# The dense head of a recommender tower: fp32 products replaced by fp32r products of split values

### Which function is being tuned?

```python
    z = _L0_rec_ref(e, L0_rec_W0, L0_rec_W1, L0_rec_W2, L0_rec_b0, L0_rec_b1, L0_rec_b2)
    z = z.reshape(z.shape[0], -1)                    # (2048, 256)
    h = jnp.concatenate([z, dense_ctx], axis=1)      # (2048, 272)
    h = jnp.maximum(h @ W_top1 + b_top1, 0.0)        # (2048, 512)
    h = jnp.maximum(h @ W_top2 + b_top2, 0.0)        # (2048, 256)
    y = h @ W_top3                                   # (2048, 1)
```

### What does the change do?

Layers one and two of the head no longer multiply fp32 values. Each operand is split into an fp32r value (hi, a rounding copy on ScalarE) and the rest (lo, a difference on VectorE), and three fp32r products are added. The 16 dense rows are placed three times, at partitions 0, 32 and 64 of a 96-row operand, with zeros between them, so that their three products are one pass. ScalarE now reads all four banks of layer one, twice each (raw and rounded), and VectorE takes the differences. GpSimd clears the 96-row area. The loads of the weights are in another order, and the dense rows and their weights are loaded three times. Layer three is as before. Its core:

```diff
-        h1 = x_copy[:, 1, 0:2 * M1, :].rearrange("p (a m) n -> p a m n", a=2)
-        h2 = prod[:, 0:2, :, :]
-        y_sb = prod[0:1, 2:4, :, :].rearrange("p a b n -> p (a b) n")
+        prod_flat = prod[:, :, :, :].rearrange("p a b n -> p (a b n)")
+        dense_raw = prod_flat[0:D_ROWS, 0:BATCH]
+        wd_raw = prod_flat[0:D_ROWS, BATCH:BATCH + H1]
+        wt1_raw = prod_flat[:, BATCH + 2 * H1:BATCH + 4 * H1]
+        wt2_raw = emb_rep[:, :, :].rearrange("p d f -> p (d f)")[:, 0:M1 * H2]
         shift_flat = x_shift[:, :, :].rearrange("p k n -> p (k n)")
-        wt1_z = shift_flat[:, 0:2 * H1].rearrange("p (k n) -> p k n", k=2)
-        wt1_d = shift_flat[0:DENSE, 2 * H1:3 * H1]
-        dense_sb = shift_flat[0:DENSE, 3 * H1:3 * H1 + BATCH]
-        wt2_sb = emb_rep[:, :, :].rearrange("p d f -> p (d f)")[:, 0:M1 * H2].rearrange("p (k n) -> p k n", k=M1)
+        wt1_hi = shift_flat[:, 0:2 * H1]
+        wt1_lo = shift_flat[:, 2 * H1:4 * H1]
+        wd_parts = shift_flat[0:D_ROWS, 4 * H1:5 * H1]
+        dense_parts = shift_flat[0:D_ROWS, 5 * H1:5 * H1 + 2 * COLS].rearrange("p (a n) -> p a n", a=2)
+        w_hi_flat = w_hi[:, :, :, :].rearrange("p a b c -> p (a b c)")
+        w_lo_flat = w_lo[:, :, :, :].rearrange("p a b c -> p (a b c)")
+        wt2_hi = w_hi_flat[:, M1 * COLS:M1 * COLS + M1 * H2]
+        wt2_lo = w_lo_flat[:, M1 * COLS:M1 * COLS + M1 * H2]
+        h1_hi = [d_hi[:, :, :], w_hi_flat[:, 0:M1 * COLS].rearrange("p (m n) -> p m n", m=M1)]
+        h1_lo = [d_lo[:, :, :], w_lo_flat[:, 0:M1 * COLS].rearrange("p (m n) -> p m n", m=M1)]
+        h1_raw = prod[:, SLOTS[0]:SLOTS[0] + 2, :, :].rearrange("p a b n -> p (a b) n")
+        h2 = prod[:, SLOTS[0] + 2:SLOTS[0] + 4, :, :]
+        y_sb = prod[0:1, SLOTS[0] + 4:SLOTS[0] + 6, :, :].rearrange("p a b n -> p (a b) n")
...
-            wait_multiplied(sp, 0, BLOCKS - 1, SLOTS[0] - 1)
             sp.wait_ge(transposed, BLOCKS)
-            sp.dma_start(wt1_z, wt1[0:2 * P, :].rearrange("(k p) n -> p k n", p=P)).then_inc(mlp_w_loaded, 16)
-            sp.dma_start(wt1_d, wt1[2 * P:2 * P + DENSE, :]).then_inc(mlp_w_loaded, 16)
-            sp.dma_start(wt2_sb, wt2.rearrange("(k p) n -> p k n", p=P)).then_inc(mlp_w_loaded, 16)
-            sp.dma_start(dense_sb, dense_t).then_inc(mlp_w_loaded, 16)
+            sp.dma_start(wt2_raw.rearrange("p (k n) -> p k n", k=M1),
+                         wt2.rearrange("(k p) n -> p k n", p=P)).then_inc(mlp_w_loaded, 16)
+            wait_contracted(sp, 0, BLOCKS - 1, SLOTS[0] - 1)
+            sp.dma_start(wt1_raw.rearrange("p (k n) -> p k n", k=2),
+                         wt1[0:2 * P, :].rearrange("(k p) n -> p k n", p=P)).then_inc(mlp_w_loaded, 16)
+            sp.wait_ge(rows_cleared, 1)
+            for q in range(3):
+                rows = slice(q * GB, q * GB + DENSE)
+                sp.dma_start(wd_raw[rows, :], wt1[2 * P:2 * P + DENSE, :]).then_inc(mlp_w_loaded, 16)
+                sp.dma_start(dense_raw[rows, :], dense_t).then_inc(mlp_w_loaded, 16)
...
+            wait_contracted(pool, 0, BLOCKS - 1, SLOTS[0] - 1)
+            nc.gpsimd.memset(prod_flat[0:D_ROWS, 0:BATCH + H1], 0.0).then_inc(rows_cleared, 1)
...
-            read_direct(2, BLOCKS - 1, BLOCKS - 1)
-
-
-            act.wait_ge(mlp_w_loaded, 16 * 7)
+
+            def round_inputs(c):
+
+                act.wait_ge(z_loaded if c < CHUNKS - 1 else last_z_loaded, 32)
+                nc.scalar.activation(p_hi[:, c, :, :], z_all[:, :, c, :], ACT.Copy).then_inc(z_hi_ready, 1)
+                if c >= 2:
+                    act.wait_ge(mlp1_done, M1 * (c - 1))
+                nc.scalar.activation(dense_parts[:, c % 2, :], dense_raw[:, c * COLS:(c + 1) * COLS],
+                                     ACT.Copy).then_inc(dense_hi_ready, 1)
             def read_h1(c):
-                for i in range(0, M1, 2):
+                for i in range(M1):
+                    bank = hid[i // NG][:, i % NG, :]
                     act.wait_ge(mlp1_done, M1 * c + i + 1)
+                    if c >= 1:
+                        act.wait_ge(h1_lo_ready, M1 * (c - 1) + i + 1)
+                    nc.scalar.activation(h1_raw[:, i, :], bank, ACT.Relu,
+                                         bias=bt1_sb[:, i:i + 1]).then_inc(h1_raw_ready, 1)
                     if c >= 2:
                         act.wait_ge(mlp2_done, M2 * (c - 1))
-                    nc.scalar.activation(h1[:, c % 2, i, :], hid[i // NG][:, i % NG, :], ACT.Relu,
-                                         bias=bt1_sb[:, i:i + 1]).then_inc(h1_ready, 1)
+                    nc.scalar.activation(h1_hi[c % 2][:, i, :], bank, ACT.Relu,
+                                         bias=bt1_sb[:, i:i + 1]).then_inc(h1_hi_ready, 1)
+
+            act.wait_ge(mlp_w_loaded, 16 * MLP_LOADS)
+
+            wait_multiplied(act, 0, BLOCKS - 1, SLOTS[0] - 1)
+            nc.scalar.activation(wt1_hi, wt1_raw, ACT.Copy).then_inc(mlp_w_hi, 1)
+            nc.scalar.activation(wd_parts, wd_raw, ACT.Copy).then_inc(mlp_w_hi, 1)
+
+            act.wait_ge(split_used, slots_before("P", 2, BLOCKS - 1, SLOTS[2]))
+            round_inputs(0)
+            round_inputs(1)
+            read_direct(2, BLOCKS - 1, BLOCKS - 1)
+
+            nc.scalar.activation(wt2_hi, wt2_raw, ACT.Copy).then_inc(mlp_w_hi, 1)
...
             for c in range(CHUNKS):
+                if c + 2 < CHUNKS:
+                    round_inputs(c + 2)
                 if c + 1 < CHUNKS:
                     read_h1(c + 1)
                 read_h2(c)
...
+            def part_inputs(c):
+                dve.wait_ge(z_hi_ready, c + 1)
+                nc.vector.tensor_tensor(p_lo[:, c, :, :], z_all[:, :, c, :], p_hi[:, c, :, :].bitcast(F32),
+                                        ALU.subtract).then_inc(z_lo_ready, 1)
+                lo = slice(2 * GB, 3 * GB)
+                dve.wait_ge(dense_hi_ready, c + 1)
+                nc.vector.tensor_tensor(dense_parts[lo, c % 2, :], dense_raw[lo, c * COLS:(c + 1) * COLS],
+                                        dense_parts[lo, c % 2, :].bitcast(F32),
+                                        ALU.subtract).then_inc(dense_lo_ready, 1)
+
+            dve.wait_ge(mlp_w_hi, 2)
+            nc.vector.tensor_tensor(wt1_lo, wt1_raw, wt1_hi.bitcast(F32), ALU.subtract).then_inc(mlp_w_lo, 1)
+            nc.vector.tensor_tensor(wd_parts[GB:2 * GB, :], wd_raw[GB:2 * GB, :],
+                                    wd_parts[GB:2 * GB, :].bitcast(F32), ALU.subtract).then_inc(mlp_w_lo, 1)
+            part_inputs(0)
+            part_inputs(1)
             sum2(BLOCKS - 2, BLOCKS - 2, TILES - 1)
             sum01(BLOCKS - 1, BLOCKS - 1, TILES - 1)
             sum2(BLOCKS - 1, BLOCKS - 1, TILES - 1)
-            dve.wait_ge(mlp_w_loaded, 16 * 7)
+            dve.wait_ge(mlp_w_hi, 3)
+            nc.vector.tensor_tensor(wt2_lo, wt2_raw, wt2_hi.bitcast(F32), ALU.subtract).then_inc(mlp_w_lo, 1)
             def bias_relu(out, bank, bias):
                 return nc.vector.tensor_scalar(out, bank, bias, 0.0, ALU.add, ALU.max)
-            def read_h1(c):
-                for i in range(1, M1, 2):
-                    dve.wait_ge(mlp1_done, M1 * c + i + 1)
-                    if c >= 2:
-                        dve.wait_ge(mlp2_done, M2 * (c - 1))
-                    bias_relu(h1[:, c % 2, i, :], hid[i // NG][:, i % NG, :],
-                              bt1_sb[:, i:i + 1]).then_inc(h1_ready, 1)
-
-            read_h1(0)
+            def part_h1(c):
+                for i in range(M1):
+                    dve.wait_ge(h1_hi_ready, M1 * c + i + 1)
+                    nc.vector.tensor_tensor(h1_lo[c % 2][:, i, :], h1_raw[:, i, :],
+                                            h1_hi[c % 2][:, i, :].bitcast(F32),
+                                            ALU.subtract).then_inc(h1_lo_ready, 1)
+
+            part_h1(0)
             for c in range(CHUNKS):
+                if c + 2 < CHUNKS:
+                    part_inputs(c + 2)
                 if c + 1 < CHUNKS:
-                    read_h1(c + 1)
+                    part_h1(c + 1)
...
             def mlp1(c):
-                pe.wait_ge(z_loaded if c < CHUNKS - 1 else last_z_loaded, 32)
+                pe.wait_ge(z_lo_ready, c + 1)
+                pe.wait_ge(dense_lo_ready, c + 1)
                 for i in range(M1):
-                    bank, cols = hid[i // NG][:, i % NG, :], slice(i * P, (i + 1) * P)
+                    bank = hid[i // NG][:, i % NG, :]
                     if c >= 1:
-                        pe.wait_ge(h1_ready, M1 * c)
-                    nc.tensor.matmul(bank, wt1_z[:, 0, cols], z_all[:, 0, c, :], start=True, stop=False)
-                    nc.tensor.matmul(bank, wt1_z[:, 1, cols], z_all[:, 1, c, :], start=False, stop=False)
-                    nc.tensor.matmul(bank, wt1_d[:, cols], dense_sb[:, c * COLS:(c + 1) * COLS],
+                        pe.wait_ge(h1_hi_ready, M1 * (c - 1) + i + 1)
+                    for k in range(2):
```

(42 more changed lines are left out.)

### What does the profiler show before the change?

How to read it: one execution, slowest core, us unless ns; L and a number is a source line. 1 busy time by engine, 2 the same in 40 slices (tenths; PEclk the granted TensorE clock), 3 DMA queues, 4 the chain that set the end, 5 groups by cost and what they waited for, 6 DMA issues and landing times.

```text
span 2591.0 us, 32288 instructions
## 1 busy us (share of the span) xinstructions
PE 2445.0 (94%) x8140; PEld 1505.2 (58%) x8140; DVE 2257.7 (87%) x2481; ACT 1760.4 (68%) x2410; POOL 1972.5 (76%) x1206
## 2 busy tenths in 40 slices
PE   1699999999999999999999999999999999999999
PEld 0355565656656565666666565666656556666643
DVE  1679999999989999999999998999999899999961
ACT  1567777767767776777777676767767676777731
POOL 6778788787878878787887878788887778855630
PEclk9799999999999999999999999999999999999999
DMA  2544453444445344444544453444445344444400
GB/s 66 136 115 123 113 140 107 126 118 129 110 112 139 107 129 115 129 110 124 128 116 123 113 139 102 125 123 122 117 117 135 102 126 122 121 119 119 117 35 0
DMA packets 194463, 296.02 MB, mean 114 GB/s; under 512 B 41251, under 2 KB 55843, under 8 KB 194286
## 3 DMA queue, kind: packets, MB, share of 16 engines
q1 hardware_dynamic: 174454, 290.48, 40.4%
q0 software_dynamic: 19968, 5.15, 2.2%
q10 hardware_dynamic: 8, 0.01, 0.0%
HBM read 285.65 MB, written 9.84 MB: 114 GB/s over the span
## 4 chain that ended last, share of the span: by engine, by line
POOL 57%; issue 21%; DVE 7%; PE 7%; ACT 6%; DMA 1%; POOLq 0%; SPq 0%; ACTq 0%; DVEq 0%
POOL p_lo L458 36%; POOL emb L447 21%; DVE prod L774 4%; PE acc L924 4%; ACT p_hi L564 3%; ACT hid L534 2%; PE acc L981 1%; DVE d_lo L785 1%; DVE stage L780 1%; PE hid L972 1%; PE hid L970 1%; DVE prod L754 1%; PE hid L971 1%; DVE part L792 0%; ACT direct L547 0%
## 5 line engine op out<-in xcount | busy, mean ns | idle before, releaser
L458 POOL TENSOR_TENSOR p_lo<-prod,p_hi 128x1024 fp32r<-128x1024 f32 x576 | 1372.9, 2391 | 365.8 <-ACT p_hi L564 360.9
L774 DVE TENSOR_TENSOR prod<-hid,x_copy 128x1024 f32<-128x1024 f32 x1024 | 1225.8, 1212 | 112.3 <-POOL p_lo L458 95.5
L924 PE MATMUL acc<-prod,w_sb 128*128 128x512 f32 (+1 forms) x2688 | 1229.7, 593 | 1.2 <-ACT direct L547 1.1
L564 ACT ACTIVATE p_hi<-prod 128x1024 fp32r<-128x1024 f32 x576 | 608.1, 1056 | 253.9 <-DVE prod L774 243.6
L924 PEld LDWEIGHTS acc<-prod,w_sb 128*128 128x128 f32 (+1 forms) x2688 | 504.3, 190 | 465.3 <-issue 426.7
L534 ACT ACTIVATE hid<-acc,b_sb 32x512 f32<-32x512 f32 x1024 | 659.7, 644 | 130.8 <-DVE prod L774 110.0
L447 POOL DMA_INDIRECT emb<-tbl_in,ids_tile x624 | 598.9, 960 | 157.1 <-issue 125.8
L924 PE MATMUL acc<-p_hi,w_hi 128*128 128x512 f32 x1152 | 555.8, 482 | 19.5 <-ACT direct L547 11.2
L572 ACT ACTIVATE d_hi<-stage 128x512 fp32r<-128x512 f32 x512 | 306.0, 598 | 289.7 <-DVE stage L780 283.1
L924 PE MATMUL acc<-p_hi,w_lo 128*128 128x512 f32 x1152 | 452.4, 393 | 0.0
L924 PE MATMUL acc<-p_lo,w_hi 128*128 128x512 f32 x1152 | 366.2, 399 | 62.6 <-POOL p_lo L458 62.2
(11 more groups left out here) (41 smaller groups left out, 666.2 us busy)
## 6 DMA issues: line engine op xcount, KB each, us to landing
x_copy<-x_scratch SPq DMA_DIRECT2D x1280, 128.0 KB, 2.9
x_shift<-x_scratch SPq DMA_DIRECT2D x441, 234.0 KB
emb<-tbl_in,ids_tile POOLq DMA_INDIRECT x624
x_scratch<-x_t SPq DMA_DIRECT2D x64, 78.0 KB
x_scratch<-x_t SPq DMA_DIRECT2D x64, 40.0 KB
z_scratch<-z SPq DMA_DIRECT2D x32, 64.0 KB
x_copy<-w_split_in SPq DMA_DIRECT2D x1, 1664.0 KB
x_copy<-z_scratch SPq DMA_DIRECT2D x2, 768.0 KB, 5.3
```

Of the source, the lines that this page charges most:

```text
L458: nc.gpsimd.tensor_tensor(p_lo[:, at, :, :], prod[:, pos, :, :], p_hi[:, at, :, :].bitcast(F32), ALU.subtract).then_inc(lo_ready, 1)
L564: nc.scalar.activation(p_hi[:, index % P_RING, :, :], prod[:, pos, :, :], ACT.Copy).then_inc(hi_ready, 1)
L774: nc.vector.tensor_tensor(prod[:, slot, :, :], left.unsqueeze(1).to_broadcast([P, PAIR, COLS]), x_copy[:, r % XC, pair * PAIR:(pair + 1) * ...
L924: return nc.tensor.matmul(bank, w, rhs, start=first, stop=last)
```

### How fast was the old version?

| what | value |
|---|---|
| time, median of 3 | 2592.85 us (2591.85 to 2593.41) |
| the profiled execution's own time | 2593.17 us |
| its span | 2591.0 us |
| PE busy | 2445.0 us (94%) |
| DVE, ACT, POOL busy | 2257.7, 1760.4, 1972.5 us |
| 2504.25 to 2591.00: PE busy | 82.88 of 86.75 us |
| 2504.25 to 2591.00: DVE, ACT busy | 11.01, 10.60 us |

### Faster or slower?

The edit saved 1.0% of the run time.

| | before | after |
|---|---|---|
| time, median | 2593.13 us (2591.85 to 2593.55) | 2567.16 us (2565.37 to 2567.86) |
| ratio | | 0.990, 95% interval 0.9882 to 0.9917 |
| span of the profiled execution | 2591.0 us | 2566.0 us |
| TensorE idle right ahead of the head | 0.82 us | 2.23 us |
| layer one, four chunks | 48.28 us | 27.69 us |

The change is faster by 26 us, 1.0%. The last three rows are read from TensorE's timeline: a stage lasts from its first product to the first product of the next stage. In the span, 20.59 us come from layer one and 5.85 us from layer two, and 1.41 us are given back ahead of the head: 25.03 of 25.0 us. A bank here is one PSUM accumulator of 512 columns: layer one fills four of them per chunk, 16 in the four chunks.

The account below looks back on a forecast made before the run. The prediction took TensorE, busy back to back in the dense head, to set the end. It summed 2592.85 - 28 (layers one and two) + 1 (returns to fp32r) + 1.8 (late start) = about 2567 us, range 2562 to 2574 us.

Parts of the forecast that it names:

- TensorE's time in the head sets the time: Dense head, last 87 us: TensorE, busy back to back, is the chain that sets the end; 28 us saved.
- The saving per bank: Layer one: a bank of three fp32 products, 2.96 us, becomes seven fp32r products, 1.6 us, saving 1.36 us.
- The sizes: Head: layer one saves 16 x 1.36 = 21.8 us, layer two 4 x 1.6 = 6.3 us, together 28 us.
- The returns from fp32 to fp32r: After layer three's fp32 products: each return to fp32r may cost some tenths, about 1 us in all.
- The new work is hidden: Layer-one banks: ScalarE's two reads, about 1.4 us, and VectorE's difference, about 0.7 us, keep up with TensorE's 1.6 us.
- The late start: Ahead of the head: about 6 us of VectorE differences before a reduction make the head start 1.5 to 2 us late.
- The way to a slower kernel: Layer-one banks: reads and differences serialize with TensorE, 2.5 us more each, 40 us, about 2607 us; slower by over 0.2%: 0.02.

### Why was the prediction right?

The forecast was 2567 us, within 2562 to 2574 us, and the kernel took 2567.16 us. Point by point:

**TensorE's time in the head sets the time: right, and this is the main cause.** In the kernel after, fp32r products of 512 columns follow each other every 0.23 us; in the kernel before, an fp32 product takes 0.86 us, or 1.05 to 1.06 us where the number of rows changes. Seven of the first replace three of the second per layer-one bank (a PSUM accumulator), and 24 replace eight per layer-two chunk. Layer one fell from 48.28 to 27.69 us and layer two from 28.16 to 22.31 us, 26.4 us together, in a head that TensorE fills almost without a gap. Each part alone brought its own share: with only layer one split the kernel took 2571.14 us, with only layer two split 2585.88 us, against 2593.13 before and 2567.16 with both. Two further passes of the dense rows per bank, 32 in all, cost 7.4 us in the time (2574.55 us) and 6.9 us in layer one, 0.21 to 0.23 us each, so there is no slack that could hide or absorb a pass. The Trainium skill, page "FP8 and Floating Point Precision", section "TensorE Precision Notes", says that true FP32 takes four passes through the array. The trace comes near it: 0.86 us for an fp32 product against 0.23 us for an fp32r one, a factor of 3.7 to 3.8. Three fp32r products are therefore a little over three quarters of one fp32 product, 5.46 of 6.87 us for a layer-two chunk with no change of shape ahead of it.

**The saving per bank: the size right, one reason not seen.** The forecast set 1.6 us against the 2.96 us of a bank before and took the difference, 1.36 us, for the price of fp32. The chain of the kernel before shows that only 0.96 us of it is: three products of 0.86 us are 2.57 us. The other 0.39 us are two changes of shape per bank, from 128 rows to the 16 dense rows and back, 0.19 to 0.20 us each. The 96-row pass ended them: it and its neighbours take 0.23 to 0.24 us. From these rows, 16 x 0.39 = about 6 us of layer one's saving is an estimate of that share. No run changed the shape alone, so the split into 0.96 and 0.39 rests on the rows of the traces. The 7.06 us of a layer-two chunk held one such change as well: behind 128 or 96 rows an fp32 chunk takes 6.87 us.

**The sizes.** Layer one was put at 21.8 us saved and brought 20.6 in the profile of the comparison; at full clock, in a second profile of the same kernel, 21.9. That agreement is in part luck. By the banks it was 21.0 us (16 x 2.96 = 47.36 less 26.36); 0.9 us more came from a wait that the forecast did not have. In the kernel before, TensorE stood still for 0.94 us between the first two chunks, because it waited for the reads of all four banks at once; the changed kernel waits bank by bank. With only layer two split, and the banks awaited one by one, layer one took 47.32 instead of 48.28 us. Layer two was put at 6.3 and brought 5.85: its chunks take 5.46 us at the least and 5.70 us directly behind layer three.

**The returns from fp32 to fp32r, put at 1 us in all: no such cost was found.** Behind fp32 products of the same shape the first fp32r product takes 0.23 us, as any other (seen with only layer one split, at 2525.51). Behind layer three, with its one-column weights, it takes 0.43 us, but there the fp32 product of the kernel before also took 1.06 instead of 0.86 us. The 0.2 us belong to the change of shape, and both kernels pay them.

**The new work is hidden: right.** ScalarE's two reads of a bank (0.69 and 0.68 us) fit the 1.61 us in which TensorE fills one, and VectorE's difference (0.69 us) more easily. With single reads of the banks layer one took 26.40 us, with double reads 26.36. Clearing the 96 rows took GpSimd 2.24 us of its idle time and moved nothing.

**The late start: right in kind and nearly in size.** It was forecast that VectorE's differences would hold back one of the interaction network's last sums (that of block 62) and with it ScalarE's last read of that network's accumulators, which the head waits for, by 1.5 to 2 us. TensorE's gap ahead of the head went from 0.82 to 2.23 us, 1.4 us: the sum began 5.96 us later (2503.71 against 2497.75), and all but 1.4 us of that was slack. With the sum made first the gap was 0.94 us and the time 2564.38 us; with 5.8 us of idle differences put ahead of that sum in the kernel before, the gap became 2.00 us there.

**What the forecast did not have: the half clock.** In the profiled execution the granted clock was 0.51 for 3.4 us near the head's start. That cost 1.3 us of layer one's 27.69 (26.36 in the second profile, where it stayed at 1.00). So the closeness is part luck. The forecast's own sum is 2567.65 us before rounding, and the profiled run took 2567.86: the half clock (+1.3 us) and the smaller savings by bank and in layer two (+0.8 and +0.5 us) were made up by the wait that went away (-0.9 us), by the returns that cost nothing new (-1 us) and by a start that was 1.4 instead of 1.8 us late.

**The way to a slower kernel, reads and differences in series with TensorE at each bank, about 2607 us: did not happen.** It would have needed 2.5 us more per bank; no wait of TensorE for a bank or a split input is in the head.

### What carries over to other kernels?

Where TensorE alone sets the time and the products are fp32, three fp32r passes of split operands pay for themselves if another engine has the time to split: 1.27 us of 6.86 per eight products here. It is more where small contractions fit into one pass: a pass of 96 rows took the same 0.23 us as one of 128, and three sets of 16 rows went into it. Look also for products of another shape among the others before you price an fp32 product by the mean: here the ones of 16 rows and the ones behind them took 0.2 us more each. Count the waits too that the new order of semaphores takes away, 0.9 us here. Price the split on the engine that has idle time and ask what stands behind the new work in its queue: here 1.4 us came from putting the differences ahead of one reduction that another engine waited for, and moving that reduction to the front gave 1.3 us of it back. Part kernels add up only by the stages, since 1 to 2 us of 2570 move from run to run.

### What did the runs show of the hardware that was not expected?

TensorE's clock fell to half after the long gap ahead of the head in two of five profiles with a gap of 2.0 to 2.24 us (the changed kernel, once in its two profiles, and the kernel before with VectorE delayed) and in none of three with a gap of 0.82 to 0.94 us. It came 0.6 to 1.4 us after work had resumed, not in the gap, and lasted 3.4 us at 0.51 in one and 6.8 us at 0.50 to 0.51 in the other, where layer one's products were fp32 and it cost 3.3 us. In that last kernel the two longest of ten runs, 2599.26 and 2600.56 us, also had the lowest mean clock (0.992 and 0.991 against 0.993 to 0.994). That a longer gap makes the fall possible fits all eight profiles, but five and three are few; what decides whether it comes stays open.

A second point is the price of a change of shape on TensorE, 0.19 to 0.20 us for the first product of the new shape, in fp32 and in fp32r alike. It shows in these places:

| products | behind the same shape | behind another shape |
|---|---|---|
| fp32, 128 rows, layer one | 0.86 us | 1.06 us (behind 16 rows, and behind layer three) |
| fp32, 16 rows | none in these kernels | 1.05 us |
| fp32, a layer-two chunk | 6.87 us (only layer one split) | 7.06 us (before) |
| fp32r, the first product | 0.23 us, also behind fp32 | 0.43 us (behind layer three's 128*1; behind 16 rows with only layer two split) |

A change between 128 and 96 rows cost nothing: both take 0.23 to 0.24 us. Where between 16 and 96 rows the price begins, no run here shows.
